# An AdaLN block with attention and experts: the order of loads, gate rows and PSUM banks at the start of the kernel

**Trace summary.** The page is one execution under the profiler, slowest core; times in us unless marked ns, Lnnn a source line. Parts: engine busy times, 40 slices in busy tenths (PEclk is TensorE's granted clock), DMA queues, the critical chain, the costliest instruction groups (busy, mean ns, idle before and its releaser), DMA issues.

```text
span 1387.2 us, 24033 instructions
## 1 busy us (share of the span) xinstructions
PE 1235.2 (89%) x7258; PEld 864.4 (62%) x7258; DVE 824.6 (59%) x2163; ACT 573.5 (41%) x1387; POOL 326.3 (24%) x488
## 2 busy tenths in 40 slices
PE   4588888888999999999999999999988529999995
PEld 1455555655666666666666666666656428888884
DVE  6356666666667766666667666666655623444443
ACT  2245555545555555555555555555540001111110
POOL 3111121111233332222333212222212520111111
PEclk7689999999999999999999999999999759999998
DMA  5311112111221222122122211212257852565630
GB/s 188 129 66 58 66 57 80 50 38 44 78 71 64 69 78 73 54 68 79 57 72 66 82 54 61 76 53 68 76 183 261 271 182 87 196 235 174 232 103 18
DMA packets 100150, 139.29 MB, mean 100 GB/s; under 512 B 9980, under 2 KB 71294, under 8 KB 99968
## 3 DMA queue, kind: packets, MB, share of 16 engines
q1 hardware_dynamic: 91536, 113.55, 24.9%
q10 hardware_dynamic: 4464, 16.25, 2.9%
q0 software_dynamic: 4096, 8.82, 1.6%
HBM read 94.50 MB, written 48.00 MB: 103 GB/s over the span
## 4 chain that ended last, share of the span: by engine, by line
PE 67%; issue 11%; ACT 6%; DMA 5%; DVE 5%; POOL 3%; SPq 2%; DVEq 0%; ACTq 0%; POOLq 0%
PE SC L676 16%; PE Z L694 14%; PE Z L841 8%; PE SC L815 8%; ACT E L876 5%; PE XA L648 5%; PE XA L726 4%; PE XA L658 3%; PE XB L658 3%; DMA xln<-in_x 3%; PE XB L648 2%; POOL Wvl L1371 1%; PE XB L713 1%; DMA out<-th 1%; POOL slots_s L1476 1%
## 5 line engine op out<-in xcount | busy, mean ns | idle before, releaser
L876 ACT ACTIVATE E<-SC,nm 128x512 f32<-128x512 f32 (+7 forms) x512 | 375.1, 739 | 426.3 <-DVE nm L1089 426.3
L1089 DVE CUSTOM_DVE_ANT_0 SC<-SC,mask 128x512 f32<-128x512 f32 (+7 forms) x512 | 375.9, 786 | 205.4 <-PE SC L676 204.2
L676 PE MATMUL SC<-XQ,XK 64*128 64x512 f32 (+3 forms) x2304 | 270.0, 366 | 55.7 <-ACT E L876 54.1
L676 PEld LDWEIGHTS SC<-XQ,XK 64*128 64x128 f32 x2304 | 187.7, 190 | 155.5 <-issue 138.6
L694 PE MATMUL Z<-E,vs 128*64 128x512 f32 (+3 forms) x1536 | 271.9, 496 | 3.0 <-DVE vs L1067 3.0
L694 PEld LDWEIGHTS Z<-E,vs 128*64 128x64 f32 x1536 | 100.3, 138 | 140.9 <-issue 128.1
L841 PE MATMUL Z<-W,hh 128*128 128x256 f32 x512 | 114.9, 383 | 2.2 <-DVE yb L1335 2.2
L815 PE MATMUL SC<-bT,W 128*128 128x256 f32 x512 | 114.7, 383 | 0.0
L815 PEld LDWEIGHTS SC<-bT,W 128*128 128x128 f32 x512 | 98.5, 193 | 13.7
L841 PEld LDWEIGHTS Z<-W,hh 128*128 128x128 f32 x512 | 97.3, 192 | 15.6 <-DVE yb L1335 2.6
L876 ACT ACTIVATION_READ_ACCUMULATOR E<-SC,nm 128x1 f32 x512 | 101.1, 197 | 0.0
(11 more groups left out here) (191 smaller groups left out, 1720.7 us busy)
## 6 DMA issues: line engine op xcount, KB each, us to landing
W<-in_w SPq DMA_DIRECT2D x32, 1024.0 KB, 8.4
z_s<-zs ACTq DMA_DIRECT2D x31, 512.0 KB, 2.6
zt<-z_s SPq DMA_DIRECT2D x24, 512.0 KB, 3.8
W<-in_wqk SPq DMA_DIRECT2D x33, 257.0 KB, 2.7
slots_s<-zt SPq DMA_DIRECT2D x16, 520.0 KB, 3.9
xb<-slots_s SPq DMA_DIRECT2D x16, 520.0 KB, 3.7
xb<-xh_s SPq DMA_DIRECT2D x24, 256.0 KB, 4.7
Wv<-in_wv SPq DMA_DIRECT2D x17, 256.0 KB, 2.7
```

Of the source, the lines that this page charges most:

```text
L676: last = pe.matmul(SC[h][:, at:at + z - a], XK[rows, ap, kp, lo:lo + P], XQ[rows, ap, qp, a:z], start=(t == 0), stop=(t == 2))
L876: act.activation(E[:, h, EOFF[kb]:EOFF[kb + 1]], SC[h][:, at:at + S - lo], ACT.Exp, bias=nm[:, h, kb:kb + 1], scale=-1.0, accum_out=rs[:, ...
L1089: dve.tensor_tensor_reduce(SC[h][:, at:at + S - lo], SC[h][:, at:at + S - lo], mask[:, 0:S - lo], 1.0, BIG, ALU.add, ALU.min, nm[:, h, kb: ...
```

**Timings so far.**

| what | value |
|---|---|
| median of 3 runs | 1383.31 us (1381.31 to 1388.11) |
| profiled execution, its own time | 1389.05 us |
| its span | 1387.2 us |
| mean granted TensorE clock | 0.942 |
| TensorE busy | 1235.2 us (89%) |
| VectorE busy | 824.6 us (59%) |
| ScalarE busy | 573.5 us (41%) |
| GpSimd busy | 326.3 us (24%) |

**Computes.**

```python
mod = (_silu(L0_c) @ L0_wmod).reshape(L0_c.shape[0], 6, 1, -1)
sa, ca, ga, sb, cb, gb = (mod[:, 0], mod[:, 1], mod[:, 2], mod[:, 3], mod[:, 4], mod[:, 5])
ga = (2 * (ga >= 0) - 1) * jnp.maximum(jnp.abs(ga), 0.25)
gb = (2 * (gb >= 0) - 1) * jnp.maximum(jnp.abs(gb), 0.25)
h = _layernorm(x, axis=-1) * (1 + ca) + sa
x = x + ga * _L0_attn_ref(h, ...)    # RMS norm, 16 heads of 64, causal mask, softmax over the queries (axis=-2), W_o
h = _layernorm(x, axis=-1) * (1 + cb) + sb
x = x + gb * _L0_ffn_ref(h, ...)     # top-1 routing to 16 experts of capacity 256, hidden 1024
return x
```

**Patch.** Six things move, all in the setup and the first two steps:

- TensorE and VectorE no longer wait for all four constants before the first step. VectorE waits for `bvB` alone; the other three are awaited where batch 1's first "post" part uses them.
- SyncE issues the first step's x tile, `bvB` and the second pair's weights ahead of the wait for the gate rows.
- VectorE computes the gate rows between and behind the scaling of the rows and the low halves, in four places instead of one.
- GpSimd splits the value weights only when the rows are scaled.
- In the first step each of the six pieces has a bank of its own (`first_bank`), out of `SC`, `Z`, `XA` and `XB`, and TensorE doesn't wait for a bank there. The value pieces, in `Z`, wait for the gate rows (`mod_rows` 5), which read `Z`.
- Before the second step's first scores TensorE waits until the banks' earlier readers are done (`at_first`).

```diff
@@ -124,6 +124,16 @@
     if kind == "v":
         return ("a", post + 3) if half % 2 == 0 else ("b", 2 * post + 3)
     return {("q", 0): ("b", 1), ("k", 0): ("b", 2), ("q", 1): ("a", post + 1), ("k", 1): ("a", post + 2)}[piece]
+def opens(st):
+
+    return isinstance(st.j, int) and st.g == -1
+
+
+def at_first(st):
+
+    return isinstance(st.j, int) and st.g == 0
 
 
 def turn_use(st):
@@ -355,6 +365,10 @@
         XA = keep.enter_context(nc.psum_tensor("XA", [P, HALF], F32))
         XB = keep.enter_context(nc.psum_tensor("XB", [P, HALF], F32))
 
+
+        first_bank = {("q", 0): XB[:, :], ("k", 0): XA[:, :], ("q", 1): SC[0][:, 0:HALF], ("k", 1): SC[0][:, HALF:S],
+                      ("v", 0): Z[:, 0:HALF], ("v", 1): Z[:, HALF:S]}
+
         names = [n for n in RISES if n not in ("scores", "negmax", "expd")]
         s = {n: sem("s_" + n) for n in names}
         scores_done = [sem(f"scores_done{h}") for h in range(2)]
@@ -371,6 +385,7 @@
         z_out = sem("z_out")
         post_out = [sem(f"post_out{k}") for k in range(2)]
         const_in = sem("const_in")
+        bv_in = sem("bv_in")
         c_in = sem("c_in")
         mod_lead = sem("mod_lead")
         mod_in = sem("mod_in")
@@ -467,13 +482,16 @@
             for b in range(1, B):
                 sp.dma_start(modB[:, b, 0:2, :].rearrange("p k d -> p (k d)"),
                              mod_s[b:b + 1, 0:2 * D].broadcast_to([P, 2 * D])).then_inc(modb0_in, 16)
+            sp.dma_start(xln[:, 0, :], x_d[TPB]).then_inc(xln_in[0], 16)
+            sp.dma_start(bvB[:, :], bv_d.broadcast_to([P, PAIRS * P])).then_inc(bv_in, 16)
+            sp.wait_ge(s["wsplit"], ONE + 1)
+            sp.dma_start(W[:, :], wqk_d[1]).then_inc(w_in, 16)
             sp.wait_ge(mod_rows, 5)
             sp.dma_start(mod_s[:, 2 * D:6 * D], modr[:, 2 * D:6 * D]).then_inc(mod_out, 16)
             sp.wait_ge(mod_out, 32)
             for b in range(B):
                 sp.dma_start(modB[:, b, 2:6, :].rearrange("p k d -> p (k d)"),
                              mod_s[b:b + 1, 2 * D:6 * D].broadcast_to([P, 4 * D])).then_inc(modb_in, 16)
-            sp.dma_start(bvB[:, :], bv_d.broadcast_to([P, PAIRS * P])).then_inc(const_in, 16)
             sp.dma_start(boB[:, :], bo_d.broadcast_to([P, D])).then_inc(const_in, 16)
             sp.dma_start(wg[:, :, :], wg_d).then_inc(const_in, 16)
             sp.dma_start(bgB[:, :], bg_d.broadcast_to([P, NE])).then_inc(const_in, 16)
@@ -514,14 +532,15 @@
                     if isinstance(st.b, int) and st.b == B:
                         load_tail(st)
                 if st.has("proj"):
-                    sp.wait_ge(s["wsplit"], st.of("wsplit", 1))
-                    settle(sp, sp_passed)
-                    sp.dma_start(W[:, :], wqk_d[(st.i + 1) % PAIRS]).then_inc(w_in, 16)
+                    if not opens(st):
+                        sp.wait_ge(s["wsplit"], st.of("wsplit", 1))
+                        settle(sp, sp_passed)
+                        sp.dma_start(W[:, :], wqk_d[(st.i + 1) % PAIRS]).then_inc(w_in, 16)
                     if st.pp == 0:
                         sp.wait_ge(wv_split, st.b * COUPLES + st.j + 1)
                         settle(sp, sp_passed)
                         sp.dma_start(Wv[:, :], wv_d[(st.j + 1) % COUPLES]).then_inc(wv_in, 16)
-                if st.has("ln"):
+                if st.has("ln") and not opens(st):
                     sp.wait_ge(s["xn"], st.n("xn"))
                     settle(sp, sp_passed)
                     sp.dma_start(xln[:, st.pp, :], x_d[(st.b + 1) * TPB + st.i]).then_inc(xln_in[st.pp], 16)
@@ -617,7 +636,6 @@
                                             hw[:, half * TPB // 2 + t, c * P:(c + 1) * P], ident[:, :])
                 last.then_inc(wide_turned, 1)
             pe.wait_ge(wide_lo, 1)
-            pe.wait_ge(const_in, 64)
 
             def step(st):
                 g, pp, ap = st.g, st.pp, st.att_par
@@ -633,7 +651,13 @@
                 def project(kind, half):
 
                     which, use = piece_use(st, (kind, half))
-                    bank = aux(which)
+                    if opens(st):
+                        bank = first_bank[(kind, half)]
+                        used[which] += 1
+                        if (kind, half) == ("v", 0):
+                            pe.wait_ge(mod_rows, 5)
+                    else:
+                        bank = aux(which)
                     assert used[which] == use
                     if kind == "q" and half == 0:
                         pe.wait_ge(s["wsplit"], st.of("wsplit", 1))
@@ -703,6 +727,9 @@
                         last = pe.transpose(bank[:, c * P:(c + 1) * P], x[:, c * P:(c + 1) * P], ident[:, :])
                     last.then_inc(auxa_full if which == "a" else auxb_full, 1)
 
+                if at_first(st):
+                    pe.wait_ge(auxb_free, st.of("auxb", -1))
+                    pe.wait_ge(auxa_free, st.of("auxa", -2))
                 for v, visit in enumerate(VISITS):
                     if st.has("att"):
                         for kb in visit:
@@ -720,6 +747,7 @@
                     if st.has("post") and v == 1:
                         if isinstance(st.b, int) and st.b == 1:
                             pe.wait_ge(wo_in, 16)
+                            pe.wait_ge(const_in, 48)
                         bank = aux("a")
                         pe.wait_ge(zx_in[pp], zx_count(st))
                         for c in range(PAIRS):
@@ -1006,33 +1036,34 @@
             taken = modr[:, 2 * D:6 * D].rearrange("p (k d) -> p k d", k=4)
             gate_in, gate_out = raw[:, 0:4:3, :], taken[:, 0:4:3, :]
             dve.wait_ge(mod_mm, 3)
-            dve.tensor_copy(taken[:, SB - 2, :], raw[:, SB - 2, :]).then_inc(mod_rows, 1)
-            dve.tensor_scalar(taken[:, CB - 2, :], raw[:, CB - 2, :], 1.0, None, ALU.add).then_inc(mod_rows, 1)
-            dve.tensor_scalar(sgn[:, 0, :, :], gate_in, 0.0, 2.0, ALU.is_ge, ALU.mult).then_inc(setup, 1)
-            dve.wait_ge(setup, 3)
-            dve.tensor_scalar(sgn[:, 0, :, :], sgn[:, 0, :, :], -1.0, None, ALU.add).then_inc(setup, 1)
-            dve.tensor_scalar(sgn[:, 1, :, :], gate_in, -1.0, 0.25, ALU.mult, ALU.max).then_inc(setup, 1)
-            dve.wait_ge(setup, 5)
-            dve.scalar_tensor_tensor(sgn[:, 1, :, :], gate_in, 0.25, sgn[:, 1, :, :], ALU.max, ALU.max).then_inc(setup, 1)
-            dve.wait_ge(setup, 6)
-            dve.tensor_tensor(gate_out, sgn[:, 0, :, :], sgn[:, 1, :, :], ALU.mult).then_inc(mod_rows, 1)
-
             for half, tiles in enumerate(halves):
                 dve.wait_ge(wide_ss, half + 1)
                 dve.tensor_scalar(wms[:, tiles], wss[:, tiles], 1.0 / D, RMS_EPS, ALU.mult, ALU.add).then_inc(wide_ms, 1)
+                if half == 0:
+                    dve.tensor_copy(taken[:, SB - 2, :], raw[:, SB - 2, :]).then_inc(mod_rows, 1)
+                    dve.tensor_scalar(taken[:, CB - 2, :], raw[:, CB - 2, :], 1.0, None, ALU.add).then_inc(mod_rows, 1)
             for half in range(2):
                 dve.wait_ge(wide_rr, half + 1)
                 for t in range(half * TPB // 2, (half + 1) * TPB // 2):
                     last = dve.tensor_scalar(hw[:, t, :], hw[:, t, :], wrr[:, t:t + 1], None, ALU.mult)
                 last.then_inc(wide_hn, 1)
+            dve.tensor_scalar(sgn[:, 0, :, :], gate_in, 0.0, 2.0, ALU.is_ge, ALU.mult).then_inc(setup, 1)
+            dve.wait_ge(setup, 3)
+            dve.tensor_scalar(sgn[:, 0, :, :], sgn[:, 0, :, :], -1.0, None, ALU.add).then_inc(setup, 1)
             for half in range(2):
                 cols = slice(half * HALF, (half + 1) * HALF)
                 dve.wait_ge(wide_hi, half + 1)
                 dve.tensor_tensor(hTl[:, 0, :, cols], SC[half][:, :].rearrange("p (c t) -> p c t", c=NC),
                                   hTh[:, 0, :, cols].bitcast(F32), ALU.subtract).then_inc(wide_lo, 1)
+                if half == 0:
+                    dve.tensor_scalar(sgn[:, 1, :, :], gate_in, -1.0, 0.25, ALU.mult, ALU.max).then_inc(setup, 1)
+            dve.wait_ge(setup, 5)
+            dve.scalar_tensor_tensor(sgn[:, 1, :, :], gate_in, 0.25, sgn[:, 1, :, :], ALU.max, ALU.max).then_inc(setup, 1)
+            dve.wait_ge(setup, 6)
+            dve.tensor_tensor(gate_out, sgn[:, 0, :, :], sgn[:, 1, :, :], ALU.mult).then_inc(mod_rows, 1)
 
             dve.wait_ge(consts, 5)
-            dve.wait_ge(const_in, 64)
+            dve.wait_ge(bv_in, 16)
 
             def step(st):
                 pp, ap = st.pp, st.att_par
@@ -1073,6 +1104,8 @@
                     which, use = piece_use(st, piece)
                     bank, free, full, name = (XB, auxb_free, auxb_full, "auxb") if which == "b" else (XA, auxa_free, auxa_full, "auxa")
                     half = piece[1]
+                    if opens(st):
+                        bank = first_bank[piece]
                     dve.wait_ge(full, st.of(name, use))
```

(3 more changed lines are left out.)

**Effect.** The edit saved 1.1% of the run time.

The changed kernel took 1369.28 us (median of 4 runs, 1367.82 to 1371.53) against 1385.71 us for the kernel before beside it, a ratio of 0.9888 with a 95% interval of 0.9862 to 0.9913. A second comparison, on another occasion, gave 1371.85 us (6 runs) against 1384.84 us (11 runs), a ratio of 0.9913 (0.989 to 0.9936). So the change brings 13 to 16 us. The forecast was 1370.5 us.

The account below looks back on a forecast made before the run. Behind the first 60 us TensorE runs the same 32 steps, so an earlier start counts: 8.8 us for projection (gate rows included) plus 7.3 for banks, about 16, less 3 given back, net 13: 1370.5 us, range 1365 to 1377.

Parts of the forecast that it names:

- The forecast lead of 13 us: Whole kernel: first scores 16 us earlier, less 3 us given back to a later x tile, net 13 us.
- That an earlier start of the first attention step comes off the end nearly in full: After setup, TensorE runs the same 32 steps, so the lead stays nearly whole unless a transfer takes it back.
- The term of 8.8 us for the start of the projection: Setup: projection starts when the low half is ready, about 28.6 us, not 37.43; 8.8 us, gate-row gain included.
- The gate rows behind the scaling, 2.4 us: Setup on VectorE: gate rows no longer hold up the scaling; of 3.1 us, 2.4 us return, low half at about 28.6.
- The six banks, 7.3 us: First step: six banks remove TensorE's waits for a free bank; pieces take 12 us, not 19.3, saving 7.3 us.
- Given back, 3 us: First attention step: its x tile queues behind 4.9 MB, lands at 49 to 52 us, wanted at about 45; costs 3 us.
- The way to slower: Rest of run: changed pauses lower TensorE's clock, costing 25 us, ending about 1395 us; chance of over 0.5% slower 0.04.

**Why the prediction was right, and what it had wrong.**

The main cause: two waits lay side by side at the start of the first step (the one that only projects), and the change removes both. TensorE waited for the constants and projected only from 37.43 us on. VectorE waited for one 128 KB tile of x until 41.45 us, because it takes the tile's statistics ahead of computing the low half of the first projected piece from its bank (ScalarE computes the high half), and TensorE gets the bank back only behind that. In the kernel before:

```profile
41.45 0.43 DVE L1048 BATCH_NORM_STATS2 lst<-xln 128x6 f32<-128x256 f32 x1 [8.02 <-DMA xln<-in_x]
...
42.31 0.74 DVE L1100 SCALAR_TENSOR_TENSOR XQ<-XB,qkb,XQ 128x512 fp32r<-128x512 f32 x1
```

That tile queued behind 4.35 MB of modulation rows, biases and weights and landed at 41.3 us; the change loads it ahead of them. With only the wait for the constants moved, the kernel took 1385.3 us, and with the tile's load moved too 1375.93, where the kernel before beside them took 1384.83. With everything changed but that load it took 1387.97 us. (There the gate rows, which end later, also delayed the tile: its statistics started at 46.70 us.)

The load moved alone, with the old wait for the constants, was not run. An estimate from the rows of the kernel before: the first piece would still be projected from 37.43 us on and ScalarE would end its high half at 41.05 (40.36 and 0.69), so VectorE would read the low half at about 41.05 instead of 42.31, 1.3 us earlier. With both moved it read it at 35.25, 7.1 us earlier. So the moved wait was worth nothing measurable without the load, and by this estimate, which no run confirms, the load would be worth little without the moved wait.

- **The time.** The forecast of 1370.5 us (1365 to 1377) held: 1369.28 and 1371.85 us. The first scores were to start at 40.6 us; they started at 39.65 and, in a second profile, at 41.13. The forecast lead of 13 us behind the first step with attention was 12.2 us at the first copy of weighted values (82.78 us against 94.97) and 11.6 us at the last one.
- **That an earlier start of the first attention step comes off the end nearly in full.** It holds nearly from the first copy of weighted values on (12.2 us there in both profiles, 11.6 and 10.3 at the last of 32). It doesn't hold from the first scores on, where the lead was 17.0.
- **The term of 8.8 us for the start of the projection is no cause by itself.** The start did move, from 37.43 to 27.61 us. But moved alone, from 37.43 to 31.60, it was worth nothing that can be measured (ratio 1.0001, 0.9984 to 1.0019): TensorE then waited 8.61 us for its bank, since VectorE was still waiting for the tile. The prediction read the idle 6.32 us in front of the projection as the wait that counts, and never priced the early load of the first tile. It came out right because the change has both, so that the wrong term had the right size: the scores start 7.9 us earlier with the constants' wait and the tile moved.
- **The gate rows behind the scaling, 2.4 us.** The first low half was to be ready at 28.6 us and was at 27.56 in the first profile and at 29.04 in the second. The setup ahead of it varies by about 1 us from one execution to the next, so it is better counted from the copy that begins the gate rows on VectorE (`E<-Z`): from there to the low half it took 10.5 us before (20.43 to 30.94), and 6.9 and 7.3 us after. So the term was worth 3.2 to 3.6 us and was sized too small. The scaling of eight tiles took 2.40 us, where the forecast had kept the 3.62 us of before, in which GpSimd worked beside it. The gate rows still stand ahead of the tile's statistics, which start at 30.51 us. From the kernel with constants and tile moved to the one that lacks only the six banks, the scores come 3.5 us earlier and the first copy of weighted values 2.6 us. That step holds the gate rows, GpSimd's order and the early weights of the second pair together; they weren't tried apart.
- **The six banks, 7.3 us.** The forecast took it as the 19.3 us from the first projection to the scores less 12. The 12 held (27.61 to 39.65 us), but not all of the rest is due to the banks: with two banks and all else changed it took 17.2 us (27.99 to 45.17), so that they are worth 5.1 us there and 5.5 us at the scores themselves. The other 2.0 us lay ahead of the fourth piece, where the kernel before also waited for the x tile and had a granted clock of 0.50 (37 to 44 us). The waits for a bank before add up to 5.9 us (2.78, 1.56 and 1.56); the forecast had counted 3.4 us and two of about 2, the first from the start of the last matmul and not from its end. At the first copy of weighted values 0.5 us are left of the banks. Most of the loss is the wait for the second tile, whose statistics start at 50.88 us with six banks and at 51.36 with two: at the second reduction of scores behind it the lead is down to 1.8 us (51.84 against 53.65). The last 1.3 us weren't traced. With the banks taken back the kernel took 1372.99 us where the changed one took 1371.85 beside it. So this term was sized about 2 us too large, and what was left of it went nearly whole to the second tile.
- **Given back, 3 us.** The second tile, the one that the first step with attention normalizes, was to land at 49 to 52 us and landed at 50.86, at the right place and for the right reason: the gate rows now end later, so that the modulation rows leave at 32.34 instead of 25.99 us, and all that follows queues behind them. From the scores to the first copy of weighted values 4.8 us were lost in one profile and 3.3 us in another (41.13 us to 82.74), against the 38.34 us that this way took before. So the size was too small in the first profile and right in the second. With this tile loaded early too, that copy came 3.3 us earlier than in the second profile (79.42), which had the same start of the scores; the way from there took 38.32 us, as before, which fits that this tile is all that was given back.
- **The way to slower**, a lower granted clock, did not come: 0.942 before, 0.955 and 0.948 after. In the setup the clock was no term at all: in the kernel with the second tile early its mean was 0.61 from 24 to 37 us, and 0.87 in the second profile of the changed kernel, and the scores started at 41.10 and 41.13 us, since both wait for VectorE.

From the tile's statistics to the first scores it is 9.1 us in three profiles with six banks (30.51 to 39.65, 31.97 to 41.10, 32.01 to 41.13), whatever the clock, and 14.3 us with two banks (30.89 to 45.17). So with six banks the chain through VectorE sets this stretch, and TensorE's speed doesn't.

On how transfers queue, the Trainium skill ("DMA: Bandwidth & Descriptors", section "Queues, rings and completion order") says that each DMA engine consumes its descriptors in ring order. The trace agrees: in the first profile of the changed kernel the output weights (`woT`), the value weights, the next pair's weights and the second tile were issued at 36.03, 36.78, 39.89 and 40.34 us and landed at 46.5, 47.3, 50.5 and 50.9, in the order of issue. It doesn't explain the second profile: there the modulation rows and all behind them left 1.3 to 1.7 us later, and the tile was read at the same 50.88 us. The queue took 17.1 us from the modulation rows to the tile and not 18.5, and why wasn't traced.

What stays open: the medians differ by 16.4 us in one comparison and 13.0 us in the other, while the profiles show 11.6 us (10.3 in the second) at the end of attention. The stretch behind it took 333.7 to 340.5 us in eight profiled executions of kernels that don't differ there. The two longest, of the kernel before (340.5) and of the one with the constants' wait and the first tile moved (339.4), had a mean granted clock of 0.71 in the first 100 us of that stretch, the other six 0.73 or 0.74. So the profile of before, in an execution 4 us over the median, is long there together with a low clock; whether the change makes such executions rarer, one profile of before can't show, and the remaining 1 to 5 us of the medians weren't traced to the change. Nor was it found why 3.4 us gained at 80 us by the early second tile shrink to 0.6 to 1.9 us by 1035 us; the changed kernel with two banks loses as much on the way (11.7 us ahead at the first copy, 9.0 at the last).

**What to carry to other kernels.**

An engine that waits with "issue" in front of it is not yet the path: look at who frees its output, and what stands ahead of that on its engine; here a small tile's statistics ahead of the first read of a bank. Where one queue carries small urgent tiles and megabytes that are wanted later, issue the small ones first: together with the moved wait for the constants, that one load brought 8.9 us of a change of six parts that brings 13 to 16, and without the load the moved wait brought nothing that could be measured. And when a lead is bought at one point, price the next transfer that must arrive before adding further terms: six banks won 5.5 us at the scores, and 0.5 us were left of it behind the wait for a tile that still stood behind 4.9 MB in the queue.

**What the runs showed of the hardware that I had not expected.**

The scaling of eight 128x256 tiles took 3.62 us on VectorE (25.46 to 29.08 us) while GpSimd split the value weights beside it, and 2.40 us in the changed kernel, in which that split comes behind it. All three profiles with the old order have 3.62 or 3.63 us, all five with the new one 2.39 or 2.40. In the changed kernel GpSimd still computed a power (1.05 us) beside the scaling without making it longer, so what slowed VectorE seems to be GpSimd's copy and subtraction of 128x512 elements; a run with that order alone changed was not made.

With the queue full, the transfers reached 410 GB/s from 44 to 50 us. The 261 GB/s that the setup before had shown from 24 to 37 us are no slower queue: that stretch begins 2 us before the modulation rows leave, and the same kernel reached 406 GB/s from 38.0 to 41.3 us. After the change the rate also began low, with 185 GB/s from 32.4 to 36.0 us. From the departure of the modulation rows to the landing of the second tile, 5.0 MB took 18.5 us, which is 271 GB/s on average. So the forecast's rate of 261 GB/s or somewhat more fitted as an average over such a queue, and the tile landed within its 49 to 52 us.

TensorE's spacing of 128x512 matmuls was 0.43 us in stretches at a granted clock of 0.50 (1.2 GHz) and 0.23 us at 1.00 (2.4 GHz). The Trainium skill ("TensorE: Matmul & The Clock Gate", section "Wait — 56ns, not 53.3ns?") gives 426.7 ns and 215.7 ns for it; the first agrees, the second is about 8% lower than these traces show for this kernel's split operands.
